# One buffer more for the normed heads, another order for the last pair of sequences, and fewer waits on TensorE in the feed-forward

## The edit

Four things are changed. The normed heads have two buffers in place of one, so the division for pair j waits for the addition of pair j-2 and not of pair j-1; the sum of squares gets a wait of its own, as it writes `head_rms`. Behind the loop the last pair's division and its sum of squares are issued ahead of the other pair's statistics, on ScalarE its squares come first, and the second-last pair's filler matmuls go from 0 and 16 to 8 and 4. In the feed-forward TensorE reads all expert numbers into registers once. There it also waits once a tile for the token columns and once a tile for the tokens; the other waits of `up`, `down` and `turn_tokens` are left out, except that the two iterations behind the last `up` wait for the second half of the hidden values and for a finished result.

```diff
--- before.py
+++ after.py
@@ -141,7 +141,7 @@
         junk = r([HALF], F16)
         stage1_at = r.at
         decay = r([2, KC * G * P])
-        heads = r([2, D])
+        heads_ring = [r([2, D]) for _ in range(2)]
         normed_cols = r([2 * KC * P])
         squared = r([2 * D])
         late_cols = r([2, 2 * D])
@@ -562,6 +562,7 @@
             def residual(j):
+                heads = heads_ring[j % 2]
                 by_head = heads.rearrange("p q (h d) -> p (q h) d", h=NH)
                 pool.wait_ge(rms_ready, j + 1)
                 nc.gpsimd.tensor_tensor(
@@ -778,10 +780,10 @@
                 attention(i)
+            square_heads(PAIRS - 1)
+            x1_cols(PAIRS - 2)
+            rms(PAIRS - 1)
             rstd(2 * PAIRS - 2)
-            x1_cols(PAIRS - 2)
-            square_heads(PAIRS - 1)
-            rms(PAIRS - 1)
             x1_cols(PAIRS - 1)
             rstd(2 * PAIRS - 1)
@@ -972,7 +974,7 @@
             pe.wait_ge(decay_ready, KC * B)
             idle(6, 0)
             values(PAIRS - 1, 1)
-            for j, n, m in ((PAIRS - 3, 0, 0), (PAIRS - 2, 2, 16), (PAIRS - 1, 2, 0)):
+            for j, n, m in ((PAIRS - 3, 0, 8), (PAIRS - 2, 2, 4), (PAIRS - 1, 2, 0)):
                 idle(n, 0)
                 pe.wait_ge(logits_read, j + 3)
                 route(j).then_inc(logits_done, 1)
@@ -999,8 +1001,6 @@
             def turn_tokens(s, q):
                 pe.wait_ge(tok_ready, s + 1)
-                if s >= 2:
-                    pe.wait_ge(tokc_ready, s - 1)
                 for j in range(2):
                     for k in range(KC):
                         last = nc.tensor.transpose(tokc_ps[q][:, P * (KC * j + k):P * (KC * j + k + 1)],
@@ -1009,10 +1009,6 @@
             def up(s, q, e, c):
-                if c == 0:
-                    pe.wait_ge(tokc_ready, s + 1)
-                    if s >= 2:
-                        pe.wait_ge(gelu_ready[1], s - 1)
                 n = 0
                 for w_at, parts in ((W1HI, (0, 1)), (W1LO, (0,))):
                     for k, j in [(k, j) for k in range(KC) for j in parts]:
@@ -1027,11 +1023,6 @@
             def down(s, q, e, c):
-                if c == 0 and s >= 2:
-                    pe.wait_ge(y_ready, s - 1)
-                if c % 4 == 0:
-                    pe.wait_ge(hid_ready[c // 4], s + 1)
-
                 both = weights[:, at(e, 1), :].rearrange("p a (m n) -> p (a m) n", m=4)
                 for j, out_, w in ((0, y_ps[q], both[:, 1::2, D * c:D * (c + 1)]),
                                    (1, y_ps[q][:, 0:D], both[:, 1, D * c:D * (c + 1)]))[::-1 if c == FC - 1 else 1]:
@@ -1040,21 +1031,23 @@
                 if c % 4 == 3:
                     last.then_inc(down_done[c // 4], 1)
-            expert_regs = [pe.alloc_register(f"expert{u}") for u in range(8)]
-
-            def load_experts(s):
-                u = s % 8
-                pe.reg_load(expert_regs[u:u + 4], tile_expert[0:1, s:s + 4])
+            expert_regs = [pe.alloc_register(f"expert{s}") for s in range(TP)]
+            pe.reg_load(expert_regs, tile_expert[0:1, 0:TP])
             def expert(s):
-                return pe.snap(expert_regs[s % 8], min_val=0, max_val=E - 1)
-
-            load_experts(0)
+                return pe.snap(expert_regs[s], min_val=0, max_val=E - 1)
+
             turn_tokens(0, 0)
             for s in range(TILES + 2):
                 q = s % 2
                 if s < TILES:
+
+
+                    pe.wait_ge(tokc_ready, s + 1)
                     e_up = expert(s)
+                else:
+                    pe.wait_ge(hid_ready[1], s - 1)
+                    pe.wait_ge(y_ready, s - 3)
                 if s >= 2:
                     e_down = expert(s - 2)
                 for c in range(FC):
@@ -1062,8 +1055,6 @@
                         up(s, q, e_up, c)
                     if c == FC // 2 and s + 1 < TILES:
                         turn_tokens(s + 1, 1 - q)
-                        if s % 4 == 2:
-                            load_experts(s + 2)
                     if s >= 2:
                         down(s - 2, q, e_down, c)
@@ -1201,8 +1192,9 @@
                         chain(ins)
                     chain(nc.vector.tensor_scalar(head_norm[:], head_norm[:], 1e-6, None, ALU.add))
                     chain(nc.vector.reciprocal(head_norm[:], head_norm[:]))
-                    if not (isinstance(j, int) and j == 0):
-                        dve.wait_ge(x1_ready, j)
+                    if j >= 2:
+                        dve.wait_ge(x1_ready, j - 1)
+                    heads = heads_ring[j % 2]
                     for q in range(2):
                         ins = nc.vector.tensor_tensor(
                             heads[:, q, :].rearrange("p (h d) -> p h d", h=NH),
@@ -1212,6 +1204,8 @@
                 def sum_squares():
                     dve.wait_ge(heads_squared, j + 1)
+                    if j >= 1:
+                        dve.wait_ge(heads_normed, j)
                     nc.vector.tensor_reduce(head_rms[:].rearrange("p q h -> p (q h)"),
                                             squared.rearrange("p (h d) -> p h d", d=HD), AX_X,
                                             ALU.add).then_inc(rms_sums, 1)
@@ -1311,13 +1306,13 @@
                 nc.vector.tensor_tensor(two, two, heads, ALU.add).then_inc(x1_ready, 1)
             divide, sum_squares = after_heads(PAIRS - 1)
+            divide()
             late_logits(PAIRS - 3)
+            sum_squares()
             stats_x1(PAIRS - 2)
-            divide()
-            sum_squares()
-            late_logits(PAIRS - 2)
             residual(PAIRS - 1)
             stats_x1(PAIRS - 1)
+            late_logits(PAIRS - 2)
             scales()
             late_logits(PAIRS - 1)
```

## What the kernel has to compute

```python
# cross-attention, per sequence and head; q = layernorm(x), k = v = ctx
C = (q @ (k.T / sqrt(DH))) * D                    # D: decay matrix of the gates
h = C / (maximum(abs(C.sum(-1, keepdims=True)), exp(-max_log_D)) + 1e-6) @ v
h = h * rsqrt(mean(square(h), -1) + 1e-6)         # per head of 32
x = x + h
# mixture of experts on t = layernorm(x), 2048 tokens of 256
route_prob = softmax(t @ switch_w + switch_b)
e = argmax(route_prob)
out = (gelu(t @ w1[e] + b1[e]) @ w2[e] + b2[e]) * max(route_prob)
x = x + out
```

## Baseline

| what | value |
|---|---|
| time, median of 3 runs | 315.82 us |
| profiled execution: its own time | 315.95 us |
| profiled execution: span in the trace | 314.2 us |
| TensorE busy over the span | 285.6 us (91%) |
| VectorE busy over the span | 247.7 us (79%) |
| 125 to 150 us: TensorE, VectorE, ScalarE busy | 21.15, 19.04, 9.19 us; granted clock 0.86 |
| 225 to 250 us: TensorE, VectorE, ScalarE busy | 24.83, 22.03, 13.26 us; granted clock 1.00 |
| 300 to 314.2 us: TensorE, VectorE busy | 5.77, 5.85 us; granted clock 0.79 |

### Its profile

One profiled execution on the slowest core, in us unless ns is written; L12 is line 12 of the kernel. 1 busy time (PEld: TensorE's weight loads), 2 busy tenths in 40 slices (PEclk: granted clock), 3 DMA queues, 4 the chain that ended last, 5 costly groups with the idle time before them and its releaser, 6 DMA issues.

```text
span 314.2 us, 8118 instructions
## 1 busy us (share of the span) xinstructions
PE 285.6 (91%) x2407; PEld 202.6 (64%) x2419; DVE 247.7 (79%) x633; ACT 180.3 (57%) x353; POOL 135.3 (43%) x153
## 2 busy tenths in 40 slices
PE   6899897999999989788976999999999999999990
PEld 2898444566666756644435777777777777777750
DVE  4673555999999998866965888898898888988661
ACT  4565595999999998423001654455455455445420
POOL 7400035386585647330257135354354455332343
PEclk9999999999999999959997999999999999999996
DMA  6899488379552571104405303222213123112100
GB/s 153 288 331 351 157 315 281 94 258 311 175 199 64 189 235 51 36 34 138 165 14 155 99 22 53 50 36 42 52 27 55 35 36 51 25 22 25 19 10 0
DMA packets 30708, 36.56 MB, mean 116 GB/s; under 512 B 6016, under 2 KB 26688, under 8 KB 30544
## 3 DMA queue, kind: packets, MB, share of 16 engines
q1 hardware_dynamic: 23824, 29.82, 28.5%
q0 software_dynamic: 4416, 5.15, 10.1%
q10 hardware_dynamic: 2432, 1.11, 1.2%
HBM read 28.50 MB, written 8.47 MB: 118 GB/s over the span
## 4 chain that ended last, share of the span: by engine, by line
PE 64%; DVE 12%; DMA 6%; POOL 4%; issue 4%; ACT 4%; POOLq 1%; DVEq 0%; SPq 0%; ACTq 0%
PE psum L1019 20%; PE psum L1038 19%; PE psum L909 6%; PE psum L926 4%; PE psum L847 4%; POOL shared L586 3%; DMA shared<-decay_dram 3%; PE psum L818 2%; PE psum L935 2%; PE psum L901 2%; DMA weights<-in_L_ffn_w_dram 2%; DVE shared L1378 2%; PE psum L1006 2%; PE psum L899 1%; DMA out_dram<-shared,scatter_now 1%
## 5 line engine op out<-in xcount | busy, mean ns | idle before, releaser
L802 ACT ACTIVATE shared<-psum,b_cols,gelu_scale 128x128 f32<-128x128 f32 x184 | 69.3, 457 | 84.3 <-PE psum L1019 84.3
L1019 PEld LDWEIGHTS psum<-shared,weights 128*128 x1104 | 78.5, 99 | 25.9 <-issue 3.4
L1019 PE MATMUL psum<-shared,weights 128*128 128x128 f16 x1104 | 93.4, 222 | 1.9 <-DVE shared L1423 1.9
L1038 PE MATMUL psum<-weights,shared 128*128 x368 | 87.6, 327 | 0.9 <-issue 0.2
L640 POOL DMA_INDIRECT out_dram<-shared,scatter_now x23 | 41.6, 1810 | 63.2 <-DVE shared L1453 62.6
L586 POOL COPY shared<-weights 32x256 f32<-32x256 f32 x48 | 27.9, 582 | 44.6 <-PE psum L909 40.8
L1248 DVE SCALAR_TENSOR_TENSOR weights<-weights,weight_scale 128x2048 f16<-128x2048 f32 x16 | 38.0, 2377 | 2.4 <-ACT weights L731 2.4
L1433 DVE SCALAR_TENSOR_TENSOR shared<-shared,hidden_scale 128x512 f16<-128x512 f32 x46 | 34.6, 751 | 1.6
L731 ACT ACTIVATE weights<-weights,weight_scale 128x2048 f16<-128x2048 f32 x16 | 32.0, 2000 | 4.0 <-DVE weight_scale L1262 4.0
L926 PE MATMUL psum<-shared 128*128 128x96 f32 x256 | 31.4, 276 | 0.4 <-DVE shared L1179 0.4
L699 ACT ACTIVATE shared<-weights 128x2048 f16<-128x2048 f32 x16 | 30.6, 1912 | 1.7 <-DMA weights<-in_L_ffn_w_dram 1.7
(11 more groups left out here) (192 smaller groups left out, 373.4 us busy)
## 6 DMA issues: line engine op xcount, KB each, us to landing
weights<-in_L_ffn_w_dram SPq DMA_DIRECT2D x16, 1024.0 KB, 7.7
x_dram<-rows SPq DMA_DIRECT2D x8, 258.0 KB, 2.7
rows<-in_x_dram SPq DMA_DIRECT2D x8, 256.0 KB, 5.9
shared<-in_ctx_dram SPq DMA_DIRECT2D x8, 256.0 KB, 5.3
shared<-in_ctx_dram SPq DMA_DIRECT2D x16, 128.0 KB, 2.2
out_dram<-rows SPq DMA_DIRECT2D x1, 2048.0 KB, 8.0
late_dram<-weights ACTq DMA_DIRECT2D x4, 256.0 KB, 6.2
shared<-late_dram SPq DMA_DIRECT2D x4, 256.0 KB, 8.2
```

Source lines behind the costliest of these rows:

```text
L802: ins = nc.scalar.activation(hidden[:, q, P * c:P * (c + 1)], hidden_ps[q][c // 4][:, P * (c % 4):P * (c % 4 + 1)], ACT.Gelu_apprx_tanh, b ...
L1019: last = nc.tensor.matmul(hidden_ps[q][c // 4][:, P * (c % 4):P * (c % 4 + 1)], part(e, w_at + F * k + P * c, P), tok_cols[:, q, P * (KC * ...
L1038: last = nc.tensor.matmul(out_, hid16[:, q, FC * P * j + P * c:FC * P * j + P * (c + 1)], w, start=(c == 0 and j == 0), stop=(c == FC - 1 ...
```

## Expected

Bounds: step-by-step waits in the last pairs' finish, and TensorE's own stream in the feed-forward. The sum 315.8 - 3.4 - 3.5 + 0.6 gave about 309.5 us; predicted 309.6 us, range 307.0 to 313.5 us.

## On the chip

New time over old: 0.9725, so faster.

The kernel takes 307.87 us after the change (median of 4 executions, 305.57 to 309.03 us), against 316.14 us before, timed beside it (median of 4, 315.5 to 317.33 us). The ratio is 0.9725, with a 95% interval of 0.966 to 0.9791: it is faster by 2.8%. The profiled execution took 308.32 us, its span is 306.6 us.

A forecast was written before the change was run, and what follows sets the result against it.

The forecast's parts named there:

- the finish of the last two pairs: Steps behind the attention loop: last division no longer waits for GpSimd, fewer fillers precede the last turn; about 3.4 us gained.
- the two stretches: Finish of the last two pairs, about 3.4 us gained, and the feed-forward, about 3.5 us gained.
- the loss at the end: Last tile's down matmuls wait for the second half of its hidden values, ready at 303.55 us; costs about 0.6 us.
- The feed-forward: TensorE's tile heads: 0.17 us of waits and registers mostly removed, plus a little for reloads; about 3.5 us over 23 tiles.
- The four fillers: Ahead of the last pair's turn, 4 in place of 16: TensorE turns the rows near 139.8 us, before the change 143.36.
- the copy, the product and the logits behind the turn: After the last pair's rows are turned: copy, routing product and logits were to keep their length.
- The second buffer in the loop: Normed heads buffer inside the attention loop: should give nothing, since VectorE is busy nearly throughout there.
- The way to the other side: Shorter fillers leave TensorE's clock low, tile-head costs stay, last down starts later: about 316 us; within 1% had chance 0.15.

## Looking back

### Why the prediction came out as it did

The main cause of the measured outcome is TensorE's stream in the feed-forward. With pairs of waits at the head of each tile a tile took 5.83 us; with the waits thinned to one for the tokens and one for the token columns, and nothing else changed, it took 5.51 us, and the stretch from the first to the last `up` matmul 125.05 us in place of 131.37; that is 6.3 us. In the changed kernel itself it is 7.1 us, and the medians differ by 8.3 us. The second cause is the finish of the last two pairs: with that part of the change alone the kernel took 311.06 us against 316.96 us.

- **The direction, the two stretches and the range.** The prediction was 309.6 us with a range of 307.0 to 313.5 us, and the kernel took 307.87 us. It named both places, and the loss at the end. That the number came so near is luck in part, because errors of both signs stood in the sum: the two gains were 11.7 us in place of 6.9, and the losses 4.1 us in place of 0.6, of which 2.4 us are a fall of the clock that is not the change's. The one of the four executions with a higher mean granted clock (0.984 against 0.976 and 0.977) took 305.57 us, which is below the range.
- **The feed-forward was mis-sized by half.** The prediction took 0.17 us a tile, which is the 0.50 us of the first down pair less the 0.33 us of the others, and came to 3.5 us; the trace has 7.1 us from the first to the last `up` matmul (131.37 to 124.25 us). Up to 0.5 us of these may be the clock: from 166 to 172 us, where this stretch begins, it was 0.72 before and 1.00 after, and with the same 0.72 the two kernels with only the feed-forward's waits thinned, or these and the registers, took 125.05 and 124.79 us. The pair was not the only place: the `up` ahead of it took 0.43 us in place of 0.34 in some tiles, and a tile with the register reload was longer by about 0.3 us, mostly at the down pair behind the reload, which took 0.49 us. The length of a tile over ten tiles, 5.83 us, against eight pieces of `up` (0.34) and `down` (0.33) and one turning (0.22), 5.58 us, would have given at least 0.25 us a tile before the change was seen.
- **What on TensorE costs.** The prediction spoke of waits and registers in one. With the registers loaded once and all waits kept a tile took 5.75 us, with the waits thinned and the reload kept 5.51 us: it is the waits. With all waits kept but parted, so that the first weight load of `up` and that of `down` wait for one semaphore each, it took 5.61 us. So two thirds of the cost lay not in how many waits there are but in how they stood at the head of a tile; whether it is the second wait on one instruction or its place in the stream isn't told apart. None of them had anything to wait for: the chain of waits has no other engine there. In both kernels six `up` matmuls of 128 columns take 0.34 us, 57 ns each, so nothing in the steady pieces changed. The Trainium skill, "TensorE: Matmul & The Clock Gate", section "Wait — 56ns, not 53.3ns?", gives 55.6 ns from one such matmul to the next at 2.4 GHz, and the trace agrees within its rounding. The same page, section "Step-by-step: what each phase is for", says that TensorE pulls weight loads ahead of matmuls in flight; a wait on a weight load that hinders this would fit the 0.50 us pair, but no run here shows it.
- **The finish of the last pairs was mis-sized, and not all of it for the reason given.** Predicted were 3.4 us, because the last pair's division no longer waits for GpSimd and fewer filler matmuls stand before the turn of its rows, and the trace has 4.6 us. The division did run beside GpSimd's addition, and the last addition ended 5.64 us after the attention loop in place of 8.51 us (6.2 us were expected). With the old fillers kept, the rows were ready as early but waited 3.7 us for TensorE; 1.7 us were gained all the same, from an earlier routing product of the second-last pair and a shorter fall of the clock. So the earlier division gives nothing without new fillers. The four fillers were priced too high: they ended with the last addition, and TensorE turned the rows 5.70 us after the loop's end, not 7.5 us. The eight new fillers ahead of the second-last pair's turn had no term in the prediction. With them the granted clock held at 1.00 from 134 to 144 us in both kernels that have them; in all six without them it fell there to 0.66 or 0.83. How much of the gain is theirs was not run. What the prediction had wrong is that the copy, the product and the logits behind the turn keep their length: from the turn to the first reduction they took 3.65 us in place of 2.91. The routing product itself began only 0.06 us later after the turn, as it waited for VectorE's logits of the pair before; the rest is VectorE, whose chain of scales ended at 143.8 us, so that it took the last logits 0.73 us after the product had ended.
- **The second buffer in the loop gives nothing, as predicted.** The loop of the kernel with it ended at 131.25 us, and of the kernels without it at 131.7 to 132.3 us where the clock held, so the buffer costs nothing; a gain of up to 0.5 us is within what these three differ by.
- **The 2.4 us lost in the loop are not the change's.** The profiled execution ran TensorE at 1.2 GHz from 52 to 56 us. The same fall, milder (a granted clock of 0.73 and 0.74 in these 4 us), is in the traces of the kernel with its waits only parted, whose attention loop is the one of before, and of the one with the old fillers; it is not in the other four runs nor in the trace of before. Where it fell the loop ended at 133.2 to 135.0 us. The kernel with the changed loop and the old feed-forward, whose clock held, ended it at 131.25 us, 3.5 us before the changed kernel's 134.77 us.
- **The loss at the end was right in cause and too small in size.** Predicted were 0.6 us, because the last down matmuls wait for the second half of the hidden values; they ended 0.7 us later after the last `up` (6.28 to 6.29 against 5.52 to 5.56 us) in all three kernels with that wait. The whole tail grew by 1.66 us in the changed kernel, 0.97 and 0.82 us in the two others, because VectorE's last finish started 1.54, 0.90 and 0.72 us after the matmuls, and 0.63 to 0.66 us in the kernels without the wait. The cause of that remainder is not settled. In just these three a packet of the instruction queue q8 falls 4 to 6 us after the last `up` matmul, near the place where the finish is late; in the kernels without the wait it falls earlier. Whether it is the cause wasn't tried.
- **The way to the other side did not come.** About 316 us was given for the case that the clock stayed low behind the shorter fillers and the head of a tile kept its cost. The granted clock was 1.00 from 136 to 152 us with the shorter fillers (0.68 from 136 to 144 us in the trace of before), and one wait at the head of a tile cost nothing that shows.

### What to carry to other kernels

An engine that is busy without a gap can still lose time to waits that are always satisfied: compare the length of one period of its stream with the sum of its steady pieces, and look for two waits on one instruction at its head; parting them, or leaving out those that another wait implies, is worth trying before anything else. A wait that is dropped in the steady state for a stronger one at the end must be priced in the tail. When a chain is made shorter, filler matmuls timed for the old chain have to be set anew with it, or they keep most of the gain. Look at the whole chain to its end: work that stood beside a wait before, as VectorE's scales here, can come to stand in the way.

### What was not expected of the hardware

Waits on TensorE that were met long before cost 0.32 us a tile, 5.5% of its feed-forward. A load of four registers in the midst of the stream cost about 0.3 us where a wait stood close behind it (5.83 against 5.75 us a tile, one load in four tiles), and nothing that shows in three of five tiles where the wait was left out (5.50 us with it and without). TensorE's granted clock fell to 0.50 from 52 to 56 us in one execution and held at 1.00 in another with the same instructions in that stretch; the attention loop ended at 134.77 us in the first and at 131.25 us in the second, a difference of the size of the spread between executions of one kernel. Eight filler matmuls in a place where TensorE had stood idle for 2.2 us went with a granted clock of 1.00 from 134 to 144 us in two kernels of two, against 0.66 or 0.83 in the six without them.
